# Loading the first keys of the second attention ahead of the rows of ones

### What is the reference?

```python
query = _split_heads(q @ wq.T + bq)
key_h = _split_heads(k @ wk.T + bk)
value = _split_heads(v @ wv.T + bv)
scores = jnp.einsum('bhqd,bhkd->bhqk', query, key_h) * scale
scores = jnp.where(mask == 0, jnp.float32(-1000000000.0), scores)
attn = jax.nn.softmax(scores, axis=-1)
x = jnp.einsum('bhqk,bhkd->bhqd', attn, value)
...
x = x + jnp.tanh(g_xattn[1]) * _L1_xattn_ref(_layernorm(x, axis=-1), ctx_1024, ctx_1024, mask_1x1xSxS2_ik0, ...)
```

### Which lines change?

SyncE no longer waits for the rows of ones before it loads the first queries and keys, but for a clearing of two columns (KEYS - 1 and KEYS, the pair across the keys' edge). The values of batch 0 are issued next, then the rows of ones behind waits of their own. GpSimd clears the rest of the padding (62 columns) after it has converted the identity; column KEYS - 1 is overwritten by the keys. VectorE instead of GpSimd fills the rows of ones and the ones beside the values, ahead of its wait for the mask.

```diff
-                    sp.wait_ge(ones_made, 2)
+                    sp.wait_ge(edge_made, 1)
                     load_keys(0)
+                    load_values(0)
+                    sp.wait_ge(pad_made, 1)
+                    sp.wait_ge(ones_made, 1)
                     for r in range(KRING):
                         for par in range(2):
                             sp.dma_start(keys[par * 64 + ROWS:par * 64 + KROWS, r].rearrange("p g k s -> p (g k s)"), one_rows[:]).then_inc(ones_in, 16)
-                    load_values(0)
                     load_keys(1)
...
-                    nc.gpsimd.memset(keys[:, :, :, :, (KT - 1) * P:].rearrange("p r g k s -> p (r g k) s"), 0.0).then_inc(ones_made, 1)
-                    pool.wait_ge(ones_made, 1)
-                    nc.gpsimd.memset(one_rows[:], 1.0).then_inc(ones_made, 1)
-                    pool.wait_ge(ones_made, 2)
-                    nc.gpsimd.memset(values_1[:], 1.0).then_inc(ones_made, 1)
+                    nc.gpsimd.memset(keys[:, :, :, :, KEYS - 1:KEYS + 1].rearrange("p r g k s -> p (r g k) s"), 0.0).then_inc(edge_made, 1)
                     nc.gpsimd.tensor_copy(ident_b[:], ident[:]).then_inc(ident_made, 1)
-                    pool.wait_ge(ones_made, 3)
+                    nc.gpsimd.memset(keys[:, :, :, :, KEYS + 1:].rearrange("p r g k s -> p (r g k) s"), 0.0).then_inc(pad_made, 1)
                     pool.wait_ge(bias_made, 1)
...
                     def values_and_rows(b):
+                        if b == 0:
+                            pool.wait_ge(ones_made, 2)
...
                     nc.vector.memset(o_ps[:], 0.0).then_inc(o_cleared, 1)
+                    nc.vector.memset(away_b[:, :, KEYS:], 0.0).then_inc(far_b_made, 1)
+                    nc.vector.memset(one_rows[:], 1.0).then_inc(ones_made, 1)
+                    nc.vector.memset(values_1[:], 1.0).then_inc(ones_made, 1)
                     dve.wait_ge(mask_in, 16)
                     nc.vector.tensor_scalar(away[:], mask[:], 0.0, FAR, ALU.is_equal, ALU.mult).then_inc(far_made, 1)
                     dve.wait_ge(far_made, 1)
-                    nc.vector.memset(away_b[:, :, KEYS:], 0.0).then_inc(far_b_made, 1)
                     nc.vector.tensor_copy(away_b[:, :, 0:KEYS], away[:]).then_inc(far_b_made, 1)
```

More of the change, by code:

```diff
@@ L545, in late_attention @@
             c.sem(n) for n in ("weights_in", "mask_in", "bias_made", "far_made", "far_b_made", "o_cleared", "ident_made"))
-        ones_made, ones_in = c.sem("ones_made"), c.sem("ones_in")
+        edge_made, pad_made, ones_made, ones_in = c.sem("edge_made"), c.sem("pad_made"), c.sem("ones_made"), c.sem("ones_in")
         away_turned, away_t_made = c.sem("away_turned"), c.sem("away_t_made")
```

### What did one profiled run look like?

The page is one execution under the profiler, slowest core; times in us unless marked ns, Lnnn a source line. Parts: engine busy times, 40 slices in busy tenths (PEclk is TensorE's granted clock), DMA queues, the critical chain, the costliest instruction groups (busy, mean ns, idle before and its releaser), DMA issues. The chain is left out here.

```text
span 2904.6 us, 78323 instructions
## 1 busy us (share of the span) xinstructions
PE 2528.7 (87%) x30115; PEld 1678.3 (58%) x30115; DVE 2285.1 (79%) x4702; ACT 2024.3 (70%) x2832; POOL 1594.1 (55%) x991
## 2 busy tenths in 40 slices
PE   6885699999999999999999999848853999999566
PEld 4553477777777777777777777638741233333255
DVE  6885799999999999999998999666665888785365
ACT  3453789898989898989988998617741566667221
POOL 3443677777777777777777777437731010010064
PEclk9997799999999999999999999959975899999678
DMA  7788433323432333333323431121144433220313
GB/s 219 250 268 223 98 85 86 78 70 84 86 79 70 85 84 78 72 81 88 78 72 74 95 75 43 34 70 52 52 118 114 71 62 64 56 52 13 96 39 93
DMA packets 269169, 261.94 MB, mean 90 GB/s; under 512 B 73866, under 2 KB 246507, under 8 KB 268779
## 3 DMA queue, kind: packets, MB, share of 16 engines
q1 hardware_dynamic: 256578, 229.67, 32.2%
q0 software_dynamic: 7168, 14.69, 1.7%
q10 hardware_dynamic: 5056, 12.61, 1.6%
HBM read 184.96 MB, written 71.33 MB: 88 GB/s over the span
## 5 line engine op out<-in xcount | busy, mean ns | idle before, releaser
L1097 POOL TENSOR_TENSOR attention_prob<-attention_prob,attention_side 128x1024 f32<-128x1024 f32 x512 | 1118.5, 2186 | 368.7 <-ACT attention_prob L1190 368.5
L1228 DVE CUSTOM_DVE_ANT_0 attention_prob<-attention_s_ps,attention_away 128x1602 f32<-128x1602 f32 x512 | 934.4, 1825 | 122.7 <-PE attention_s_ps L1140 110.9
L1190 ACT ACTIVATE attention_prob<-attention_prob,attention_lowest 128x1602 f32<-128x1602 f32 x512 | 837.0, 1635 | 140.4 <-DVE attention_lowest L1228 134.6
L1150 PE MATMUL attention_t_ps<-ident,attention_prob 128*128 128x128 f32 (+1 forms) x6656 | 868.6, 278 | 7.6 <-POOL attention_prob L1097 7.6
L1150 PEld LDWEIGHTS attention_t_ps<-ident,attention_prob 128*128 128x128 f32 (+1 forms) x6656 | 717.2, 141 | 205.4 <-issue 184.4
L1201 ACT COPY attention_turned_sb<-attention_t_ps 128x512 f32<-128x512 f32 x1024 | 543.4, 581 | 56.3 <-PE attention_t_ps L1150 43.4
L1243 DVE TENSOR_TENSOR attention_turned_sb<-attention_t_ps,attention_side_t 128x512 f32<-128x512 f32 (+1 forms) x640 | 438.6, 685 | 59.8 <-PE attention_t_ps L1150 59.8
L1164 PE MATMUL attention_o_ps<-attention_turned_sb,attention_values 128*8 128x128 f32 x13312 | 459.5, 273 | 0.0
L1164 PEld LDWEIGHTS attention_o_ps<-attention_turned_sb,attention_values 128*8 128x8 f32 x13312 | 311.5, 89 | 77.0 <-ACT attention_turned_sb L1201 37.3
L792 ACT ACTIVATE attention1late_prob<-attention1late_b_ps 128x1024 f32<-128x1024 f32 (+1 forms) x256 | 261.8, 1023 | 123.9 <-PE attention1late_b_ps L730 118.8
L829 DVE CUSTOM_DVE_ANT_0 attention1late_waste<-attention1late_a_ps,attention1late_away 128x449 bf16<-128x449 f32 x512 | 296.8, 624 | 62.0 <-PE attention1late_a_ps L699 59.1
(11 more groups left out here) (236 smaller groups left out, 2647.9 us busy)
## 6 DMA issues: line engine op xcount, KB each, us to landing
attention_mask<-in_mask SPq DMA_DIRECT2D x32, 800.5 KB, 6.8
k_stack<-context_part SPq DMA_DIRECT2D x48, 400.2 KB, 4.7
attention_side<-in_side SPq DMA_DIRECT2D x32, 512.0 KB, 4.2
v_rows<-context_v_stage SPq DMA_DIRECT2D x16, 832.0 KB
attention_values<-v_rows SPq DMA_DIRECT2D x64, 208.0 KB, 2.8
attention_queries<-q_stack SPq DMA_DIRECT2D x64, 192.0 KB, 4.8
context_ctx_t<-in_ctx_t ACTq DMA_DIRECT2D x14, 800.5 KB, 6.3
attention_keys<-k_stack SPq DMA_DIRECT2D x64, 150.2 KB
```

Source lines behind the costliest of these rows:

```text
L1097: nc.gpsimd.tensor_tensor(prob[:, n % NSLOT, 0:GT * P], prob[:, n % NSLOT, 0:GT * P], side[:, qt], ALU.mult).then_inc(weighted, 1)
L1150: last = nc.tensor.transpose(t_ps[0:m, bank, j * P:(j + 1) * P], prob[:, (step * HG + j) % NSLOT, kt * P:kt * P + m], ident[:])
L1190: nc.scalar.activation(prob[:, n % NSLOT], prob[:, n % NSLOT], ACT.Exp, bias=lowest[:, u:u + 1], scale=-1.0, accum_out=total[:, u:u + 1]). ...
L1228: nc.vector.tensor_tensor_reduce(prob[:, n % NSLOT].rearrange("p (a k) -> p a k", a=2), s_ps[:, :, 0:HALF], away[:, qt].rearrange("p (a k) ...
```

### What were the times without the change?

| What | us |
|---|---|
| Median of 3 runs | 2908.06 |
| The runs | 2899.75 to 2911.8 |
| Profiled execution, its own time | 2906.4 |
| Profiled execution, span of the trace | 2904.6 |
| TensorE busy in the span | 2528.7 (87%) |
| VectorE busy | 2285.1 (79%) |
| ScalarE busy | 2024.3 (70%) |
| GpSimd busy | 1594.1 (55%) |

### What happened to the run time?

Change in run time: -0.22%.

Over 20 runs each, the kernel takes 2894.39 us with the change and 2902.73 us without it (medians); the ratio is 0.9978, with a 95% interval of 0.9968 to 0.9989, so 3 to 9 us faster. The runs with the change reach from 2891.04 to 2909.75 us, those before from 2897.54 to 2911.8 us. The profiled execution is one of the long ones, 2907.69 us with a span of 2905.9 us; its span is 1.3 us longer than the one before, and the gain cannot be read from the spans.

What follows compares the result with a forecast made beforehand. The prediction took the second attention's opening to be bound by a chain of single steps, with no engine busy. Queries issued 5.6 us earlier, with that gain reaching the end nearly whole, gave 2902 us, range 2894 to 2909.

Steps and rivals of the forecast that it cites:

- About 5.6 us faster, at 2902 us in a range of 2894 to 2909 us: Whole kernel: the 5.6 us gained in the second attention's opening reaches the end; within 0.5% had chance 0.94.
- The queries go out 5.6 us earlier: Second attention's opening: SyncE, waiting only for the edge, issues the queries from about 2227.6 instead of 2233.2.
- The first score starts 5.6 us earlier too: Second attention's opening: TensorE's first score begins near 2238.2 instead of 2243.80.
- The mask is ready in time: Second attention's opening: VectorE fills until some 2231.7, masking runs alone and shorter, mask ready by about 2237, hardly late.
- VectorE's fill of the rows of ones: Second attention's opening: VectorE now fills them first, from about 2226.8, taking 3.5 us even at GpSimd's pace.
- the values' ones: Second attention's opening: VectorE's fill of the ones beside the values, about 1.4 us, before the masking.
- The feared way to slower: Opening: VectorE's fills and GpSimd's clearing delay each other 8 us or more, mask late, about 2911 us; chance 0.02.
- The gain reaches the end nearly whole: After the opening: nothing of the 400 us behind changes, so the 5.6 us, 0.2% of the time, should remain.

### Why was the prediction right, and where it missed?

The main cause is the early issue of the first queries and keys in the second attention's opening: TensorE's first scores start 3.7 us sooner, and that is worth about 4 us of the time. It is only half of the 8.3 us between the medians (2902.73 and 2894.39 us, ratio 0.9978); the rest goes with TensorE's mean granted clock in the runs, which in the traces differs in the experts that follow. The end of this section works this out. With these loads moved ahead and the fills left on GpSimd, the kernel took 2896.7 us against 2902.27 us before (ratio 0.9975). With the fills on VectorE and the loads behind them, it took 2900.5 us (ratio 0.9996), not clear of the noise.

- **About 5.6 us faster, at 2902 us in a range of 2894 to 2909 us.** The time came out inside, 0.4 us above the lower edge, and the mechanism was the right one; but that the time fits is in part luck. The sum started from three runs with a median of 2908.06 us, and twenty runs put the kernel before at 2902.73 us, 5.3 us lower. The opening gave 3.7 us and not 5.6. And some 4 us that go with the clock were not in the sum at all.
- **The queries go out 5.6 us earlier.** They went out 5.65 us earlier. GpSimd cleared the edge in 0.15 us, and SyncE was the later of the two.
- **The first score starts 5.6 us earlier too.** This step missed: it moved 3.7 us. The forecast kept the old distance of 4.25 us between the last key issue and the first score; with the change it is 6.04 us. Why is not shown. The loads now run beside others, the mask and the weights ahead of them and the values of batch 0 behind them. With the values put back behind the rows of ones, the first score came 1.15 us sooner, which would be the larger part of the missing 1.9 us; but single executions of kernels with the same order of keys and values differ by up to 1.3 us, and a collision with the mask and the weights was not isolated.
- **The mask is ready in time.** It was. VectorE's fill of the rows of ones took 3.47 us (3.5 forecast), the values' ones 1.02 us (1.4 forecast), and the masking, alone at last, 0.55 us instead of 4.03 us. TensorE had turned the mask 4.5 us before the keys came. The shortening of the masking is real and worth nothing: the path runs through the keys. The feared way to slower, that VectorE's fills and GpSimd's clearing hold each other up by 8 us, did not come. They overlapped for only 0.6 us, and GpSimd's clearing of the padding took 1.74 us, as it did with the fills left on GpSimd.
- **The gain reaches the end nearly whole.** To the end of the attention it does. Six kernels were traced: the one before, the change, and the four variants in the table below. Their first score starts 12.3 to 20.6 us into the phase, and the work from there to the last second scoring takes 443.3 to 444.4 us in all of them. The first of the second scores moved with the first score, by 3.8 us. Behind it the forecast left something out. The second experts' routing took 59.1 to 72.1 us in the six profiles, longest where the granted TensorE clock stayed at 0.50 for 30 us and shortest where it rose to 1.00 early, and that outweighs the opening in a single run.

The difference of the medians, 8.3 us, is therefore not the opening's worth. (Means lie closer: 2903.4 us for the 35 runs of before taken beside the four variants, and 2897.1 us for the change, 6.3 us apart.) Each run also has its mean granted clock. One line of common slope through 103 runs of the six kernels (20 of the change, these 35 of before, and 12 of each variant), with a height of its own for each kernel, gives 2.46 us less for each 0.001 of clock. The heights, read at a clock of 0.932, stand in the table; their differences have standard errors of 0.3 to 0.4 us.

The comparison at equal clock hides part of the gain. TensorE's clock stood at 0.50 through the opening, from 2226 to 2240 in the traces before and after, and less waiting at half clock raises the mean clock by itself: 3.7 us less make 3.7 x (0.932 - 0.50) / 2900 = 0.0006, or 1.4 us on that line. The last column puts this back.

| Kernel | first score, against before | time at clock 0.932 | time against before, corrected |
|---|---|---|---|
| before | 0 | 2900.7 | 0 |
| the change | -3.7 | 2897.9 | -4.2 |
| loads early, fills left on GpSimd | -5.3 | 2897.8 | -4.8 |
| fills on VectorE, loads behind them | -0.3 | 2900.6 | -0.2 |
| the change, values behind the rows of ones | -4.9 | 2897.9 | -4.6 |
| the change, loads held back by three copies on ScalarE | +3.0 | 2902.2 | +2.6 |

The time follows the first score, and the opening's worth is about 4 us. The kernel with the loads held back, whose median is 1.8 us below before although its first score is 3.0 us later, falls in line as well: none of its 12 runs had a clock of 0.930 or less, and 12 of the 35 runs before did. Whether the change also makes the clock rise earlier, or chance dealt it more runs at a high clock (15 of 20 above 0.930, against 23 of 35), these runs don't settle.

### What carries over to other kernels?

Ask of an opening what the first load really needs to be cleared, and issue the load behind that alone; everything that is needed 20 us later can wait behind it. When a load is moved up, look at what is queued with it: of the 5.6 us by which the loads were moved up only 3.7 us reached the first use here, and the values queued right behind them may account for about one of the missing two. And a gain of a few microseconds is read from fixed marks in the trace and from comparisons at equal clock, because the moment at which the clock rose made 13 us of difference between single executions here, three times the gain.

### What did the runs show of the hardware?

VectorE and GpSimd held each other up. Beside GpSimd's fill of the rows of ones, which ended at 2233.19, the masking took 4.03 us and ended at 2233.68; in the kernel with the loads early and the fills left on GpSimd the fill ended at 2232.54 and the masking at 2233.03. Both times it ended 0.49 us after GpSimd's instruction, about the 0.55 us that it takes with GpSimd idle. In the first of the two the masking's record starts 0.04 us ahead of the fill's, and still it is the masking that took longer. GpSimd was slowed too: where its conversion of the identity ran beside VectorE's conversion of the mask, the two took 0.67 and 1.31 us; with the change, where they ran at different times, 0.28 and 0.63 us. The Trainium skill's page "SBUF — State Buffer" says in "Who interferes with whom" that a tensor_scalar in a two-port mode and a GpSimd instruction exclude each other for a whole instruction; the numbers 0.49 and 0.55 agree, though no run here shows in which mode the masking ran.

The fill of three partitions with 4096 bf16 elements took VectorE 3.47 us and GpSimd 3.50 us, as long as GpSimd's fill of 128 partitions with as many (3.51 us): the number of partitions made no difference. The number of elements in a row did: GpSimd cleared 64 per partition in 0.15 us and 1984 in 1.74 us.

TensorE's clock rose at different moments of the same routing work, between the executions shown, and the work took 59 to 72 us. Of the seven stretches shown, four were at 0.50 or 1.00; the other three lie between, as they would if the clock changed within them. The Trainium skill's page "TensorE: Matmul & The Clock Gate" says in "What's actually happening" that only these two settings occur and that the moment of the rise varies from run to run; the six profiles agree, with a spread of 13 us for this stretch, and the 35 runs of one kernel, the one before, had mean clocks from 0.927 to 0.933.
